# A half's masks made by VectorE in two places: at the end of one pair of tiles and in the middle of the next

## The edit

The four mask operations of a half were made together. Now the first two (`one_hot`, `same_src`) stay where they were, at the end of a pair of tiles, and the other two (`earlier`, `dup`) are a helper of their own, which is called in the middle of the next pair. The making of `idx` is moved behind them, also into the middle: for a turn's first half from the end of the last pair of the round before to the middle of the round's first, and for its second half from the end of the first pair to the middle of the second. Beside the queries the order stays as it was.

```diff
@@ vector_masks
-        last = k0 + BATCH - 1
         dve.tensor_tensor(out=self.OH[:, h, :, :], in0=cut(g.iota_b, 0, [0, BATCH], [1, P]),
                           in1=cut(g.rel, k0, [1, BATCH], [0, P]), op=ALU.is_equal)
         dve.tensor_tensor(out=self.S[:, h, :, :], in0=self.KB[:, h, :, :], in1=cut(g.src, k0, [1, BATCH], [0, P]),
                           op=ALU.is_equal).then_inc(self.s_oh, BATCH)
+
+    def vector_earlier(self, dve, i, h):
+        g, fin = self.g, self.fin
+        last = i * U + h * BATCH + BATCH - 1
         dve.wait_ge(self.s_oh, fin(last))
         dve.tensor_tensor(out=self.junk[:, :, :], in0=self.S[:, h, :, :], in1=cut(g.lower_b, 0, [0, BATCH], [1, P]),
                           op=ALU.mult).then_inc(self.s_low, 1)
...
-def vector_start(graph, dve, turn):
-    graph.vector_masks(dve, turn, 0)
-    graph.vector_rows(dve, turn, 0)
-
-
 def vector_middle(graph, dve, turn, p):
-    if p == 2:
-        graph.vector_rows(dve, turn + 1, 0)
+
+
+    if p < 4:
+        graph.vector_earlier(dve, turn + p // 2, p % 2)
+    if p < 3:
+        graph.vector_rows(dve, turn + p // 2, p % 2)
 
 
 def vector_end(graph, dve, turn, p, last):
...
     if p < 3:
         graph.vector_masks(dve, turn + (p + 1) // 2, (p + 1) % 2)
-    if p == 0:
-        graph.vector_rows(dve, turn, 1)
     if p == 3:
         graph.vector_rows(dve, turn + 1, 1)
     if p == FIVE - 1 and not last:
-        vector_start(graph, dve, turn + 2)
+        graph.vector_masks(dve, turn + 2, 0)
...
-                vector_start(graph, dve, 0)
+                graph.vector_masks(dve, 0, 0)
                 rounds(dve, pairs)
...
-                vector_start(graph, dve, first_turn)
+                graph.vector_masks(dve, first_turn, 0)
...
 # queries0_phase, pair(), for each half: the same order as before
                     graph.vector_masks(dve, i + FIRST, 0)
+                    graph.vector_earlier(dve, i + FIRST, 0)
                     graph.vector_rows(dve, i + FIRST, 0)
```

More of the change, by code:

```diff
@@ L1032, in pair @@
                     graph.vector_masks(dve, i + FIRST, 1)
+                    graph.vector_earlier(dve, i + FIRST, 1)
                     graph.vector_rows(dve, i + FIRST, 1)
```

## What the kernel has to compute

```python
agg = jax.ops.segment_sum(x[nbr], dst, num_segments=n)      # edge aggregation
cnt = jax.ops.segment_sum(jnp.ones((nbr.shape[0],), x.dtype), dst, num_segments=n)
mean = agg / jnp.maximum(cnt, 1.0)[:, None]
return x @ W1.T + b1 + mean @ W2.T + b2
...
qkv = (x @ Wqkv.T + bqkv).reshape(B, N, 3, H, D)            # mixing: projections
qn = _normalize(q) * (scale * temperature)
kn = _normalize(k) * scale
kv_mod = jnp.einsum('bhni,bhnj,bhne->bhije', kn, kn, vN)   # keys
```

## Baseline

| what | value |
|---|---|
| time, median of 3 runs | 5053.85 us (5049.46 to 5063.78) |
| the profiled execution's own time | 5046.38 us |
| its span in the profile | 5044.2 us |
| busy in the span: PE, DVE, ACT, POOL | 3587.7, 3320.4, 1762.1, 2869.7 us |
| mean granted TensorE clock | 0.814 of full speed |
| indirect DMA issues of the first layer's edges | 880, first at 180.5 us, last at 2163.9 us |

### Its profile

One profiled execution on the slowest core, in us unless ns is written; L12 is line 12 of the kernel. 1 busy time (PEld: TensorE's weight loads), 2 busy tenths in 40 slices (PEclk: granted clock), 3 DMA queues, 4 the chain that ended last, 5 costly groups with the idle time before them and its releaser, 6 DMA issues. The chain is left out here.

```text
span 5044.2 us, 85240 instructions
## 1 busy us (share of the span) xinstructions
PE 3587.7 (71%) x14952; PEld 2267.7 (45%) x14955; DVE 3320.4 (66%) x9089; ACT 1762.1 (35%) x5462; POOL 2869.7 (57%) x2337
## 2 busy tenths in 40 slices
PE   0578677676899999962683896777777767139992
PEld 0344322222576666652572564444444335126662
DVE  4665576667788888864345565777787777215555
ACT  1344344344222222231001462666566665101110
POOL 1666588688788888813331236777777771442220
PEclk9999888778899999986556997776677786569996
DMA  9577677677677777773233443444444441322225
GB/s 294 99 129 124 108 120 118 94 118 110 109 117 117 113 115 110 111 226 81 86 92 125 119 119 87 119 117 118 117 121 118 118 118 27 121 96 63 63 63 171
DMA packets 441770, 578.98 MB, mean 115 GB/s; under 512 B 63973, under 2 KB 382908, under 8 KB 439221
## 3 DMA queue, kind: packets, MB, share of 16 engines
q0 software_dynamic: 185920, 285.92, 32.5%
q1 hardware_dynamic: 247038, 259.00, 18.5%
q10 hardware_dynamic: 8716, 33.03, 1.6%
HBM read 317.74 MB, written 260.83 MB: 115 GB/s over the span
## 5 line engine op out<-in xcount | busy, mean ns | idle before, releaser
L330 POOL DMA_INDIRECT agg<-rows,idx x880 | 1525.9, 1734 | 460.2 <-ACT rows L308 204.2
L2664 POOL DMA_INDIRECT ring<-projected,ix x832 | 814.0, 978 | 253.6 <-issue 230.7
L2954 PE MATMUL pa<-weighted,one_hot 128*128 128x264 f32 x1760 | 744.4, 549 | 292.5 <-DVE weighted L2796 282.2
L343 PE MATMUL pr<-XN,mt 128*128 x1760 | 661.6, 464 | 21.0 <-ACT rows L308 0.5
L2954 PEld LDWEIGHTS pa<-weighted,one_hot 128*128 128x128 f32 x1760 | 383.7, 253 | 553.2 <-issue 263.1
L1815 POOL DMA_INDIRECT expert_out<-yo,row_i x190 | 182.9, 962 | 553.3 <-DVE row_i L1864 498.2
L314 ACT ACTIVATE mt<-pm 128x128 f32<-128x128 f32 x880 | 241.8, 275 | 720.1 <-PE pm L352 710.0
L308 ACT ACTIVATE rows<-pr 128x260 f32<-128x260 f32 x880 | 340.6, 387 | 364.4 <-PE pr L343 251.2
L2805 DVE TENSOR_TENSOR XN<-pa,XN 128x264 f32 x880 | 376.4, 428 | 88.2 <-PE pa L2954 62.0
L2796 DVE TENSOR_TENSOR weighted<-ring,step_weight 128x264 f32<-128x264 f32 x880 | 366.2, 421 | 78.8 <-issue 75.5
L2884 ACT ACTIVATE one_hot<-distance,ones 128x128 f32<-128x128 f32 x880 | 353.4, 402 | 157.7 <-PE pa L2954 135.2
(11 more groups left out here) (388 smaller groups left out, 6120.8 us busy)
## 6 DMA issues: line engine op xcount, KB each, us to landing
src_rows<-srows SPq DMA_DIRECT2D x110, 512.0 KB
agg<-WS ACTq DMA_DIRECT2D x16, 1625.0 KB, 27.4
agg_in<-agg SPq DMA_DIRECT2D x40, 650.0 KB, 7.4
xi<-expert_in SPq DMA_DIRECT2D x190, 128.5 KB, 2.2
y_in<-expert_out SPq DMA_DIRECT2D x30, 640.0 KB, 7.0
expert_in<-zrow SPq DMA_DIRECT2D x25, 642.5 KB, 5.8
agg<-rows,idx POOLq DMA_INDIRECT x880
ring<-projected,ix POOLq DMA_INDIRECT x832
```

Source lines behind the costliest of these rows:

```text
L330: pool.indirect_dma_start(out=self.g.agg[a][:, :], out_offset=bass.IndirectOffsetOnAxis(ap=self.IDX[:, h, j:j + 1], axis=0), in_=self.R[:, ...
L343: pe.matmul(self.pr[:, j % 2, 0:GW], self.MT[:, j % 4, :], cut(self.g.XN, at * GW, [1, GW]), start=True, stop=True).then_inc(self.s_r, 1)
L2664: pool.indirect_dma_start(out=cut(RG, (b * U + j) * XW, [1, XW]), out_offset=None, in_=flat(g.xp, 0, [XW, NP], [1, XW]), in_offset=bass.In ...
L2954: pe.matmul(pa[:, j % 4, 0:AW], OH[:, j % 4, :], PR[:, j % 4, :], start=True, stop=True).then_inc(s_pa, 1)
```

## Expected

Beside the keys GpSimd's scatters were taken to set the pace; beside the projections ScalarE's wait for VectorE's sums stalled TensorE. Gains of about 10 + 10 + 2 = 22 us gave 5032 us, range 4995 to 5062 us.

## Measured

The edit saved 0.51% of the run time.

The changed kernel took 5034.76 us (median of 6 runs, 5030.3 to 5039.53), the kernel before 5058.1 us in its 6 runs: a ratio of 0.9949, with a 95% interval of 0.9938 to 0.9961. The change makes the kernel 0.5% faster, some 26 us of 5058 (20 to 31).

The account below looks back on a forecast made before the run.

Parts of the forecast that it names:

- likeliest case: Whole kernel: faster by over 0.3%, chance 0.54; within 0.3% had 0.35, slower by over 0.3% had 0.11.
- a stall of TensorE of 1.07 us in two pairs of five: Beside the projections: TensorE's stall behind ScalarE's wait for VectorE's sums goes, 2 us a round, 10 us in five rounds.
- the term of the waits: Beside the projections: TensorE's 1.07 us stall goes in about two pairs of five, 10 us in five rounds.
- The middle's new work is cancelled by the earlier start: Beside the projections: work moved into a pair's middle costs nothing net, as the pair starts earlier.
- the pace: Beside the keys: GpSimd's scatters set it, 2.05 us each with issue, 65.6 us for a round's 32 steps.
- 12 us were forecast: Beside the keys: 10 us over both passes from GpSimd's waits for rows, and about 2 us at each stage's start.
- The other side: Beside the keys: `idx` 5 to 8 us later delays loads; ScalarE and GpSimd wait, 40 us back, 5072 us.

## Looking back

### Why the prediction was right

The main cause of the measured 26 us: beside the projections VectorE forms its sums before `earlier`, `dup` and `idx` and no longer behind them, so ScalarE starts the square roots sooner, and the copies that stand behind them in its order hold TensorE up less. ScalarE's wait for the sums fell from 55.8 to 13.6 us. With the new order beside the projections alone the kernel was 18 us faster (ratio 0.9965, 0.9952 to 0.9978), with it beside the keys alone 9 us (0.9982, 0.9973 to 0.9991).

- The time. 5032 us was forecast for a kernel at 5054, a gain of 22 us; it took 5034.8 us beside 5058.1, a gain of 23 by the medians and 26 by the ratio. Direction, size and likeliest case were right.
- Beside the projections the mechanism was right and one term was missing. The forecast counted a stall of TensorE of 1.07 us in two pairs of five, 10 us in all. Six traces show what was won, two with the old order there (418.3 and 427.1 us from the first to the last bias addition) and four with the new one (404.4 to 405.7 us): 17.7 us in the mean. Of these, 10.4 are TensorE's waits for ScalarE's copies (89.9 and 92.1 us before, 79.7 to 81.7 after), as sized. The other 7.3 us are TensorE being busy less for the same 1040 matmuls (319.7 and 327.4 us, then 314.8 to 318.7), at a mean granted clock of 0.94 to 0.95 for 0.92 to 0.93. The forecast had no term for the clock. That the shorter waits brought the higher clock is not shown; the runs show only that they came together. That the term of the waits came out so well is in part luck: it was taken from one stall in one pair.
- How short operations that depend on each other fill time shows in the trace of before: the three operations that make `idx` start 0.26 to 0.29 us apart and last 0.17 to 0.23. The Trainium skill, page Perfetto Trace Analysis, section "Summary: the profiler window per engine type", says that decoding and the travel of semaphores lie outside the reported window of VectorE and ScalarE; the trace agrees with that, but does not measure them apart.
- "The middle's new work is cancelled by the earlier start" held in part, and it is what keeps the gain below the work that was moved. Some 44 us of work left the ends of pairs (8.9 us in each of five rounds: `earlier` and `dup` of four halves and `idx` of two), and 18 were won. In one pair, followed before and after, the roots came 3.1 us sooner behind the bias addition and the next bias addition only 0.8 us, because the moved work stands ahead of it. With 46 us of spare work at the ends of pairs, and the middle as in the change, the stretch became 45 us longer and ScalarE's wait for the bias addition went from 30.9 to 64.2 us. Of these 45, 28 are TensorE's waits for ScalarE's copies and 18 are TensorE being busier at a lower clock (0.90 for 0.94), so that VectorE's work costs its own length there is not shown.
- Beside the keys: the pace was named rightly, and the sum was about right by the time. 12 us were forecast, 9 measured (5 to 14 by the interval). GpSimd's waits for rows fell from 63.1 to 49.5 us, and as forecast: the two long ones at the start of a pass by 4.0 us (25.0 and 23.3, then 22.9 and 21.4), all others by 9.6. But its scatters became longer, which the forecast left out: 1.775 us in the mean for 1.732 (557.26 us for 314, 547.45 for 316), which over 320 steps gives 14 us back; the keys' stretch stayed at 683.0 us for 681.1. The other traces bear this out: 1.730 us in another one with the old order beside the keys, 1.755 to 1.761 in four with the new order. Why the scatters became longer stays open. Part of what TensorE won (56 us less waiting for products) went into 22 us more busy time at a lower clock (0.77 for 0.81), and VectorE and ScalarE wait more for GpSimd's queue, VectorE 82.1 us for 33.9. With 47 us of spare work for VectorE there the stretch was 5.5 us longer than in a trace without it from the same chip (682.1 for 676.6), so VectorE is nearly off the path.
- Where the 9 us of the keys come from shows only over a longer way. From the last bias addition of the projections to the last products of the queries the two traces with the old order beside the keys took 1572.7 and 1578.2 us, the five with the new one and no spare work there 1560.6 to 1573.8 us, 7 us less in the mean. These traces are from at least three chips and up to 13 us apart, so this supports the 9 us and does not divide them.
- The other side, 40 us lost because the keys' loads stand behind a later `idx`: the wait came, the loss did not. ScalarE waited for these loads 14 times in place of 2, 103.6 us for 39.4. It cost GpSimd, which sets the pace, next to nothing: during the 12 of these waits that do not stand at the start of a pass (1.3 to 6.8 us each), and in the 2 us behind each, GpSimd waited 0.8 us in all for ScalarE's rows.
- Open is how the projections' gain splits between `idx` and the two mask operations. With `idx` alone in the middle there, and the new order beside the keys, the time was 0.9976 of before (0.9966 to 0.9985), only 3 us beyond the keys' share; but that trace has a projections' stretch of 408.8 us at the clock of before (0.93), nearly as short as with the whole change, while ScalarE still waits 47.3 us for the sums.

### What to carry to other kernels

Where engines pass one tile round and each works in a fixed order, ask of a block of side work which result it stands ahead of: put first what the next engine waits for, and the block into the time of its answer. Expect a gain well below the work that is moved, since it stands ahead of the next result instead; follow the path to both (here 18 us for 44). When an untouched engine sets a stage's pace, most of what the others win there only changes the names of the waits. And compare TensorE's busy time for the same matmuls before an unexplained difference between two traces is put down to chance: here 7.7 of 8.8 us between two traces of the same order were its granted clock.

### What the runs showed of the hardware that was not expected

With a few more VectorE operations in an early stage a later, untouched stage was slower. In all four kernels with spare work, which were the only ones with more VectorE instructions than the changed kernel, the second layer's edge aggregation took 1131.9 to 1151.1 us; in the other five profiled kernels 1106.8 to 1109.9 us. VectorE's operations there are as long as before; it has more time in which it waits for nothing that the profile shows, ahead of one operation in each of 54 turns. The changed kernel, over that stage:

```profile
DVE weighted L2798 <- issue: 75.4, 54, 1.7
```

with spare work beside the keys and no extra semaphore:

```profile
DVE weighted L2807 <- issue: 121.1, 54, 4.8
```

It is not the chip, since another kernel on one of the same chips took 1107.4 us. What makes it was not tried: the four kernels have more VectorE instructions and also one more buffer in the stage with the spare work. That the place of a loop's instructions matters would fit, and is only argued. It is why a time alone misleads for a kernel with added work: 44 of 89 us, and 34 of 48, stood in a stage that the edit does not touch.

GpSimd's scatters are not of one length: the same instruction takes 1546 ns at the shortest and 1554 at the median over the kernel before, 3412 at the longest, and 1.73 us in the mean beside the keys.
